# An LSTM recurrence with a residual: one VectorE instruction moved ahead of another in every time step

## The chip, the cores and the metric

The kernel runs on one core of a Trainium2 chip. The metric is the device time of one execution in microseconds (us). TensorE (PE) does the matmuls, VectorE (DVE) and ScalarE (ACT) the elementwise work; each of them takes its instructions in the order in which the program wrote them, and they wait for one another through semaphores.

## The reference

Four sequences of 512 steps with 256 features run through an LSTM with 256 hidden units; the input is added to its output. The initial hidden state is `cond_1024`, the initial cell state is zero.

```python
xW = einsum('ntd,dk->tnk', x, Wx) + b          # x (4, 512, 256), Wx (256, 1024)
def step(carry, xw_t):                         # 512 times, one after the other
    prev_h, prev_c = carry                     # (4, 256) each
    a = xw_t + prev_h @ Wh                     # Wh (256, 1024)
    i, f, o = sigmoid(a[:, 0:256]), sigmoid(a[:, 256:512]), sigmoid(a[:, 512:768])
    g = tanh(a[:, 768:1024])
    next_c = f * prev_c + i * g
    next_h = o * tanh(next_c)
    return (next_h, next_c), next_h
out = x + hs                                   # hs: all next_h, (4, 512, 256), f32
```

## The kernel before

**Tiling.** All is f32. The 256 hidden units lie on the 128 partitions in two halves, `m` = 0 and 1 (`M` = 2), so that a tile of one half holds 128 partitions times 4 sequences (`N`). A step needs the whole hidden state, both halves, before any gate of it is complete. The kernel writes sigmoid as a tanh of half the argument, so ScalarE only ever computes tanh (and one copy).

**Staging.** Eight time steps make a chunk (`STEPS` = 8, `CHUNKS` = 64). Per chunk SyncE loads the next chunk's `x`, loads `x` again for the residual, and stores the finished rows. TensorE multiplies the next chunk's `x` with `Wx` at t = 4 and 5, VectorE adds the bias at t = 6 (`make_x_part`) and turns a part of it at t = 7 (`turn_x_part`), and at the end of t = 7 TensorE injects these products into the accumulators of the next chunk. The output rows of a chunk are turned back at t = 0 and added to `x` at t = 1 of the next one. `now` is the number of the step, which all semaphores of the recurrence count.

**One step, by engine.** On each engine the order is that of the program text.

- TensorE (`step` in the block of `@block.tensor`): it waits for `h_done[0]` and issues `rows(0, BA)`, `units(0, f_units[0])`, `rows(0, BB)`, which need only half 0 of the hidden state; then it waits for `h_done[1]` and issues `rows(1, BA)` (this ends `gates_done[BA]`), `units(1, ...)` (`f_done[0]`), `rows(1, BB)` (`gates_done[BB]`), the forget gate of half 1 (`f_done[1]`), the output gates (L431, `o_done`), and at most steps two matmuls that only keep the engine busy (`keep_busy`, L406). `BA` holds the gates i and g of half 0, `BB` those of half 1.
- VectorE (`step` in `@block.vector`): `turn(BA)` and `turn(BB)` (L325) transpose the i and g gates from PSUM into `a_bank` (PSUM) and `turned_b` (SBUF); `forget(m)` (L330) computes the forget product of half m from `tanh_f` and `half_d`, half of the old cell; `update(m)` (L336) is a scan that makes the new cell; `hidden(m)` (L343) makes half m of the new hidden state.
- ScalarE: for each half, `tanh_f` (L216) as soon as `f_done[m]` is there, then the tanh of the turned i and g gates (L222, waits for `gates_turned`); then for each half `tanh_o` (L225) and `tanh_c` (L227, waits for `cell_done[m]`), and last `half_d` (L228).

**Who waits for what around the change.** `turn(k)` waits for `gates_done[k]` of TensorE; `forget(m)` waits for `tanh_f_done[m]` of ScalarE; `update(m)` waits for `forgotten[m]` (VectorE's own) and `tanh_ig_done[m]` (ScalarE), two semaphores; `hidden(m)` waits for `tanh_done[m]`. In the block of TensorE, at t = 7, the injection of the next chunk also waits for `gates_turned` of both and `tanh_f_done` of both.

Of the kernel before, what the change touches and what calls it, by code (L numbers as in the profile page):

```python
# [5 lines left out]
def lstm_residual_kernel(nc: bass.Bass, x: bass.AP, cond: bass.AP, w_x: bass.AP, w_h: bass.AP, bias: bass.AP,  # L6
# [36 lines left out]
    with ctx:  # L43
# [87 lines left out]
        def h_at(m, t):  # L131

            at = (t % STEPS + 1) * WIN
            return h_pad[:, m, at:at + N]
# [96 lines left out]
        def _(dve):  # L231
# [19 lines left out]
            def make_x_part(chunk):  # L251
                dve.wait_ge(x_acc_done, chunk + 1)
                nc.vector.tensor_tensor(x_part[:], x_acc[:, 0:GC], bias_rows[:], ALU.add).then_inc(x_part_made, 1)

            def turn_x_part(chunk):
                dve.wait_ge(x_part_made, chunk + 1)
                nc.vector.transpose(x_part_units[:], x_part[:, UNIT_COLUMNS]).then_inc(x_part_turned, 1)
# [35 lines left out]
            def turn_back(chunk):  # L293

                for m in range(M):
                    dve.wait_ge(h_done[m], chunk * STEPS + (STEPS + 1))
                nc.vector.transpose(h_rows[:], h_pad[:, :, WIN:].rearrange("p m (t c) -> p m t c", c=WIN)[:, :, :, 0:N]
                                    ).then_inc(h_turned_back, 1)

            def residual(chunk):  # L300
                dve.wait_ge(h_turned_back, chunk + 1)

                dve.wait_ge(x_here_loaded, (chunk + 1) * (Q * DMA))
                nc.vector.scalar_tensor_tensor(out=y_rows[:], in0=h_rows[:], scalar=0.5, in1=x_here[:],
                                               op0=ALU.mult, op1=ALU.add).then_inc(y_made, 1)

            def step(chunk, t, first, ahead):
                now = chunk * STEPS + (t + 1)

                if not first and t == 0:  # L310
                    turn_back(chunk - 1)
                if not first and t == 1:
                    residual(chunk - 1)
                if ahead and t == 2:

                    dve.wait_ge(x_next_loaded, (chunk + 2) * (Q * DMA))
                    nc.vector.transpose(x_units[:], x_next[:]).then_inc(x_turned, 1)
                if ahead and t == X_PART_AT:
                    make_x_part(chunk + 1)
                if ahead and t == X_PART_AT + 1:  # L320
                    turn_x_part(chunk + 1)

                def turn(k):
                    dve.wait_ge(gates_done[k], now)
                    nc.vector.transpose(turned[k], gates[k][:, 0:W]).then_inc(gates_turned[k], 1)  # L325

                def forget(m):

                    dve.wait_ge(tanh_f_done[m], now)
                    nc.vector.scalar_tensor_tensor(out=scan_in[m][:, K * N + K - 1:2 * K * N:K], in0=tanh_f[:, m, :], scalar=1.0,  # L330
                                                   in1=half_d[:, m, :], op0=ALU.add, op1=ALU.mult).then_inc(forgotten[m], 1)

                def update(m):
                    dve.wait_ge(forgotten[m], now)
                    dve.wait_ge(tanh_ig_done[m], now)
                    nc.vector.tensor_tensor_scan(cell[:, m, :, :].rearrange("p n k -> p (n k)"), scan_in[m][:, 0:K * N],  # L336
                                                 scan_in[m][:, K * N:2 * K * N], 0.0, ALU.mult,
                                                 ALU.add).then_inc(cell_done[m], 1)

                def hidden(m):  # L340

                    dve.wait_ge(tanh_done[m], now)
                    nc.vector.scalar_tensor_tensor(out=h_at(m, t), in0=tanh_o[:, m, :], scalar=1.0,  # L343
                                                   in1=tanh_c[m], op0=ALU.add,
                                                   op1=ALU.mult).then_inc(h_done[m], 1)

                turn(BA)
                turn(BB)
                forget(0)
                update(0)  # L350
                forget(1)
                update(1)
                hidden(0)
                hidden(1)

            for t in range(STEPS):
                step(0, t, True, True)
            with dve.Fori(1, CHUNKS - 1) as k:
                for t in range(STEPS):
                    step(k, t, False, True)  # L360
            for t in range(STEPS):
                step(CHUNKS - 1, t, False, False)
# [142 lines left out]
```

## Time and profile before

| | us |
|---|---|
| time, median of 3 runs | 1054.75 |
| the 3 runs | 1052.39, 1063.25, 1054.75 |
| the profiled execution's own time | 1052.39 |
| its span in the trace | 1050.3 |
| PE busy | 1029.1 |
| DVE busy | 697.8 |
| ACT busy | 620.2 |

The span runs from the first to the last instruction of the program in the trace. Busy time is the time in which at least one instruction of an engine was under way; instructions of one engine overlap, and the ends of matmuls are modelled in the trace, so that a busy TensorE is not one at its peak. A step is one period of the recurrence: 512 of them lie one behind the other in the span.

### The profile page before, as it was taken

How to read it: one execution, taken by the hardware profiler on the slowest of the kernel's cores; microseconds unless marked ns; L12 is line 12 of the kernel's file. 1: busy time of each engine (PE TensorE's matmuls, PEld its weight loads, DVE VectorE, ACT ScalarE, POOL GpSimd, SP SyncE). 2: the span in 40 equal slices, each digit the busy share in tenths (PEclk: the TensorE clock that was granted, in tenths of full speed). 3: DMA queues.
4: the chain of work that ended last, by engine and by line, in shares of the span. 5: the costliest groups of instructions: out<-in, count | busy, mean ns of one | idle time of the engine just before them, and what ended most of it. 6: DMA issues, size and time to landing. Idle time of an engine off the chain costs nothing.

```text
span 1050.3 us, 105684 instructions
## 1 busy us (share of the span) xinstructions
PE 1029.1 (98%) x45316; PEld 835.7 (80%) x45316; DVE 697.8 (66%) x4453; ACT 620.2 (59%) x4610; POOL 0.7 (0%) x6
## 2 busy tenths in 40 slices
PE   5999999999999999999999999999999999999997
PEld 4888887888888887888888878888888878888885
DVE  4566666666666666666666666666666666666664
ACT  2466666556666666566666665566666665666664
POOL 0000000000000000000000000000000000000000
PEclk9999999999999999999999999999999999999999
DMA  3000000000000000000000000000000000000000
GB/s 91 5 7 7 6 6 7 6 6 7 6 6 6 6 6 6 6 7 6 6 7 6 6 7 6 6 7 6 6 7 6 6 7 6 6 7 6 6 6 7
DMA packets 32111, 8.76 MB, mean 8 GB/s; under 512 B 31584, under 2 KB 31584, under 8 KB 32096
## 3 DMA queue, kind: packets, MB, share of 16 engines
q1 hardware_dynamic: 31488, 8.41, 3.7%
q8 instruction: 11, 0.18, 0.1%
q10 hardware_dynamic: 608, 0.14, 0.1%
q14 instruction: 4, 0.03, 0.0%
HBM read 6.43 MB, written 2.10 MB: 8 GB/s over the span
## 4 chain that ended last, share of the span: by engine, by line
PE 98%; SPq 1%; issue 0%; DMA 0%; DVE 0%; ACT 0%; DVEq 0%
PE gates L414 28%; PE o_units L431 27%; PE x_acc L406 19%; PE f_units L423 12%; PE x_acc L372 7%; PE gates L380 2%; PE o_units L394 2%; PE f_units L387 1%; SPq L151 1%; DMA wh_raw<-in_L_cond_Wh_dram 0%; SPq L155 0%; DVE wh L237 0%; ACT scan_both L222 0%; DVE wh L234 0%; DVE a_bank L325 0%
## 5 line engine op out<-in xcount | busy, mean ns | idle before, releaser
L414 PEld LDWEIGHTS gates<-wh,h_pad 128*32 128x32 f32 x16384 | 333.1, 111 | 172.2 <-DVE h_pad L343 157.5
L414 PE MATMUL gates<-wh,h_pad 128*32 128x64 f32 x16384 | 425.6, 227 | 1.3 <-DVE h_pad L290 0.9
L216 ACT ACTIVATE tanh_f<-f_units 128x4 f32<-128x4 f32 x1024 | 175.1, 171 | 369.3 <-PE f_units L423 369.3
L423 PE MATMUL f_units<-h_pad,wh 128*32 128x4 f32 x16384 | 368.3, 173 | 0.7 <-issue 0.7
L423 PEld LDWEIGHTS f_units<-h_pad,wh 128*32 128x32 f32 x16384 | 329.1, 111 | 0.7 <-issue 0.7
L431 PE MATMUL o_units<-h_pad,wh_o 128*64 128x4 f32 x8192 | 327.1, 202 | 0.7 <-issue 0.7
L431 PEld LDWEIGHTS o_units<-h_pad,wh_o 128*64 128x64 f32 x8192 | 283.9, 139 | 8.7 <-issue 0.7
L325 DVE STREAM_TRANSPOSE a_bank<-gates 128x64 f32<-128x64 f32 x512 | 136.0, 266 | 163.8 <-PE gates L414 153.1
L406 PE MATMUL x_acc<-wh,zeros 128*32 128x256 f32 x772 | 240.3, 393 | 0.0
L336 DVE TENSOR_TENSOR_SCAN cell<-scan_both 128x12 f32<-128x12 f32 x1024 | 187.0, 183 | 68.0
L225 ACT ACTIVATE tanh_o<-o_units 128x4 f32<-128x4 f32 x1024 | 169.6, 166 | 12.8 <-PE o_units L431 4.5
L330 DVE SCALAR_TENSOR_TENSOR scan_both<-tanh_f,half_d 128x4 f32<-128x4 f32 x1024 | 137.4, 134 | 0.5 <-ACT tanh_f L216 0.5
L343 DVE SCALAR_TENSOR_TENSOR h_pad<-tanh_o,tanh_c 128x4 f32<-128x4 f32 x512 | 83.9, 164 | 74.7 <-ACT tanh_c L227 22.1
L325 DVE STREAM_TRANSPOSE turned_b<-gates 128x64 f32<-128x64 f32 x512 | 128.1, 250 | 0.5
L222 ACT ACTIVATE scan_both<-turned_b 128x8 f32<-128x8 f32 x512 | 108.8, 213 | 0.0
L227 ACT ACTIVATE tanh_c<-cell 128x4 f32<-128x4 f32 x512 | 105.6, 206 | 4.5
L222 ACT ACTIVATE scan_both<-a_bank 128x8 f32<-128x8 f32 x512 | 92.5, 181 | 17.0
L227 ACT ACTIVATE a_bank<-cell 128x4 f32<-128x4 f32 x512 | 91.0, 178 | 17.2
L228 ACT ACTIVATE half_d<-cell 128x8 f32<-128x8 f32 x512 | 101.1, 197 | 0.0
L372 PE MATMUL x_acc<-wx,x_units 128*32 128x256 f32 x1024 | 83.3, 399 | 9.3 <-DVE x_units L273 9.3
L343 DVE SCALAR_TENSOR_TENSOR h_pad<-tanh_o,a_bank 128x4 f32<-128x4 f32 x512 | 81.2, 159 | 5.7 <-ACT a_bank L227 2.1
L406 PEld LDWEIGHTS x_acc<-wh,zeros 128*32 128x32 f32 x772 | 53.8, 109 | 5.8
(42 smaller groups left out, 258.3 us busy)
## 6 DMA issues: line engine op xcount, KB each, us to landing
x_next<-in_x_dram SPq DMA_DIRECT2D x256, 8.0 KB
x_here<-in_x_dram SPq DMA_DIRECT2D x256, 8.0 KB
out_dram<-y_rows SPq DMA_DIRECT2D x256, 8.0 KB
wx_raw<-in_L_cond_Wx_dram SPq DMA_DIRECT2D x8, 128.0 KB, 3.5
wh_raw<-in_L_cond_Wh_dram SPq DMA_DIRECT2D x8, 128.0 KB, 2.9
bias_raw<-in_L_cond_b_dram ACTq DMA_DIRECT2D x4, 32.0 KB, 3.1
h_rows<-in_cond_dram ACTq DMA_DIRECT2D x4, 1.0 KB
```

The costliest lines, as they stand in the source:

```text
L216: nc.scalar.activation(tanh_f[:, m, :], f_units[m][:, t * N:(t + 1) * N], ACT.Tanh).then_inc(tanh_f_done[m], 1)
L222: nc.scalar.activation(ig, of_step(AB[m], t), ACT.Tanh).then_inc(tanh_ig_done[m], 1)
L225: nc.scalar.activation(tanh_o[:, m, :], o_units[m][:, t * N:(t + 1) * N], ACT.Tanh).then_inc(o_tanh_done, 1)
L227: nc.scalar.activation(tanh_c[m], cell[:, m, :, K - 1], ACT.Tanh, scale=0.5).then_inc(tanh_done[m], 1)
L325: nc.vector.transpose(turned[k], gates[k][:, 0:W]).then_inc(gates_turned[k], 1)
L336: nc.vector.tensor_tensor_scan(cell[:, m, :, :].rearrange("p n k -> p (n k)"), scan_in[m][:, 0:K * N], scan_in[m][:, K * N:2 * K * N], 0.0 ...
L343: nc.vector.scalar_tensor_tensor(out=h_at(m, t), in0=tanh_o[:, m, :], scalar=1.0, in1=tanh_c[m], op0=ALU.add, op1=ALU.mult).then_inc(h_don ...
L372: last = nc.tensor.matmul(x_acc[q * R:(q + 1) * R, 0:GC], x_units[:, b * R:(b + 1) * R], wx[:, b, q, :], start=b == 0, stop=b == M - 1, ti ...
L406: nc.tensor.matmul(x_acc[0:R, GC:2 * GC], zeros[:], wh[:, 0, 0, :], start=False, stop=True, tile_position=(0, 0), skip_group_check=True)
L414: last = nc.tensor.matmul(gates[k][q * R:(q + 1) * R, columns], h_stationary(b, t), wh[:, b, q, k * W + columns.start:k * W + columns.stop ...
L423: last = nc.tensor.matmul(bank[q * R:(q + 1) * R, t * N:(t + 1) * N], wh[:, b, q, at:at + R], h_at(b, t - 1), start=False, stop=b == M - 1 ...
L431: last = nc.tensor.matmul(o_units[m][p * 2 * R:(p + 1) * 2 * R, t * N:(t + 1) * N], wh_o[:, b, m, p * 2 * R:(p + 1) * 2 * R], h_at(b, t - ...
```

## The change

In every step VectorE's first three instructions are put in another order: `forget(0)` is issued between `turn(BA)` and `turn(BB)`, and no longer behind both. What the instructions compute, their tiles and their semaphores stay as they are; the blocks of the other engines are unchanged.

```diff
@@ -345,8 +345,8 @@
                                                    op1=ALU.mult).then_inc(h_done[m], 1)
 
                 turn(BA)
+                forget(0)
                 turn(BB)
-                forget(0)
                 update(0)
                 forget(1)
                 update(1)
```

## Rows read from the trace of the kernel before

**Rows 1.** The page, part 1: busy time, share of the span, instructions of each engine.

```profile
PE 1029.1 (98%) x45316; PEld 835.7 (80%) x45316; DVE 697.8 (66%) x4453; ACT 620.2 (59%) x4610; POOL 0.7 (0%) x6
```

**Rows 2.** The view of waits: who waited for whom, total us, times, longest.

```profile
PEld gates L414 <- DVE h_pad L343: 157.5, 441, 0.4
DVE a_bank L325 <- PE gates L414: 153.1, 409, 1.6
```

**Rows 3.** The timeline of a t = 2 step: start us, us, engine, instruction, idle before.

```profile
508.00 0.27 DVE L325 STREAM_TRANSPOSE a_bank<-gates 128x64 f32<-128x64 f32 x1 [0.28 <-PE gates L414]
508.09 0.17 ACT L216 ACTIVATE tanh_f<-f_units 128x4 f32<-128x4 f32 x1 [0.65 <-PE f_units L423]
...
508.19 0.25 DVE L325 STREAM_TRANSPOSE turned_b<-gates 128x64 f32<-128x64 f32 x1
508.30 0.18 ACT L222 ACTIVATE scan_both<-a_bank 128x8 f32<-128x8 f32 x1
508.36 0.12 DVE L330 SCALAR_TENSOR_TENSOR scan_both<-tanh_f,half_d 128x4 f32<-128x4 f32 x1
...
508.47 0.21 ACT L222 ACTIVATE scan_both<-turned_b 128x8 f32<-128x8 f32 x1
508.58 0.18 DVE L336 TENSOR_TENSOR_SCAN cell<-scan_both 128x12 f32<-128x12 f32 x1
508.59 0.17 ACT L225 ACTIVATE tanh_o<-o_units 128x4 f32<-128x4 f32 x1
508.68 0.14 DVE L330 SCALAR_TENSOR_TENSOR scan_both<-tanh_f,half_d 128x4 f32<-128x4 f32 x1
...
508.80 0.18 ACT L227 ACTIVATE a_bank<-cell 128x4 f32<-128x4 f32 x1
508.86 0.18 DVE L336 TENSOR_TENSOR_SCAN cell<-scan_both 128x12 f32<-128x12 f32 x1
...
509.01 0.16 DVE L343 SCALAR_TENSOR_TENSOR h_pad<-tanh_o,a_bank 128x4 f32<-128x4 f32 x1
509.08 0.21 ACT L227 ACTIVATE tanh_c<-cell 128x4 f32<-128x4 f32 x1
...
509.22 0.16 PEld L414 LDWEIGHTS gates<-wh,h_pad 128*32 128x32 f32 x8 [0.39 <-DVE h_pad L343]
...
509.32 0.16 DVE L343 SCALAR_TENSOR_TENSOR h_pad<-tanh_o,tanh_c 128x4 f32<-128x4 f32 x1
...
509.39 0.30 PEld L414 LDWEIGHTS gates<-wh,h_pad 128*32 128x32 f32 x16
...
509.92 0.27 DVE L325 STREAM_TRANSPOSE a_bank<-gates 128x64 f32<-128x64 f32 x1 [0.44 <-PE gates L414]
```

**Rows 4.** The timeline, end of t = 6: `hidden(1)` and the transpose behind it.

```profile
501.19 0.16 DVE L343 SCALAR_TENSOR_TENSOR h_pad<-tanh_o,tanh_c 128x4 f32<-128x4 f32 x1
...
501.27 0.31 DVE L257 STREAM_TRANSPOSE x_part_units<-x_part 128x128 f32<-128x128 f32 x1
```

**Rows 5.** The timeline, end of t = 7 and the start of the next t = 0.

```profile
503.11 0.16 DVE L343 SCALAR_TENSOR_TENSOR h_pad<-tanh_o,tanh_c 128x4 f32<-128x4 f32 x1 [0.15 <-ACT tanh_c L227]
...
504.02 0.27 DVE L325 STREAM_TRANSPOSE a_bank<-gates 128x64 f32<-128x64 f32 x1
```

**Rows 6.** The timeline, t = 0 (from 504.02) and the start of t = 1.

```profile
505.13 0.20 ACT L227 ACTIVATE tanh_c<-cell 128x4 f32<-128x4 f32 x1
...
505.37 0.16 DVE L343 SCALAR_TENSOR_TENSOR h_pad<-tanh_o,tanh_c 128x4 f32<-128x4 f32 x1
...
506.05 0.27 DVE L325 STREAM_TRANSPOSE a_bank<-gates 128x64 f32<-128x64 f32 x1 [0.35 <-PE gates L414]
```

**Rows 7.** VectorE's timeline, chunk 0: `turn(BA)` of two steps that follow each other.

```profile
20.30 0.27 DVE L325 STREAM_TRANSPOSE a_bank<-gates 128x64 f32<-128x64 f32 x1 [1.31 <-PE gates L414]
...
23.48 0.27 DVE L325 STREAM_TRANSPOSE a_bank<-gates 128x64 f32<-128x64 f32 x1 [1.16 <-PE gates L414]
```

**Rows 8.** Busy by stretch: us, PE, PEld, DVE, ACT, POOL, granted clock, DMA share, GB/s.

```profile
100.00:1000.00 900.00, 898.67 (x40157) 728.93 (x40161) 611.74 (x3913) 547.17 (x4081) 0.00 (x0) 1.00 0.03 6
```

## Prediction

> **What bounds the kernel now.** I read the page's busy times first, then the waits, then the timeline of single steps. The page says that TensorE is busy for 98% of the span [rows 1]; taken alone that would make it the bound, and the change does not touch it. The waits say otherwise: 441 times TensorE's weight loads waited for a hidden state of VectorE, 157.5 us in all, and 409 times VectorE's first transpose waited for TensorE's gates, 153.1 us [rows 2]. Two engines that wait for each other in turn are a loop: the bound is the latency of one step, from `turn(BA)` to the next `turn(BA)`, 1.92 us [rows 3].
>
> The timeline of one step shows the loop's links. I count from the start of `turn(BA)`, 508.00 in [rows 3]; the rows are rounded to 0.01 us. `tanh_f` of half 0 starts at 0.09, `turn(BB)` at 0.19, the i and g tanh of half 0 at 0.30, `forget(0)` at 0.36, the i and g tanh of half 1 at 0.47, `update(0)` at 0.58, `forget(1)` at 0.68, `tanh_c` of half 0 at 0.80, `update(1)` at 0.86, `hidden(0)` at 1.01, `tanh_c` of half 1 at 1.08, `hidden(1)` at 1.32, the next `turn(BA)` at 1.92.
>
> Which half ends last at TensorE? `hidden(0)` ends at 1.17 and the loads start at 1.22, 0.05 later. Between 1.22 and 1.39 it loads two groups of eight, `rows(0, BA)` and `units(0, ...)`, so a group takes some 0.085. The 16 loads at 1.39 are two groups more, `rows(0, BB)` and `rows(1, BA)`, and the latter could start at about 1.475. But `hidden(1)` ends at 1.48, and with the same 0.05 its loads come at 1.53. So TensorE stands for some 0.06 us waiting for half 1, and it is half 1's chain that sets the step: `turn(BB)`, i and g tanh, `update(1)`, `tanh_c`, `hidden(1)`, `rows(1, BA)`.
>
> Where does that chain have room? `update(1)` needs two things. `forget(1)` ends at 0.82, and the scan starts at 0.86, 0.04 behind it. The i and g tanh of half 1 ends at 0.68. How soon could a scan follow such a tanh? Half 0 tells: that tanh ends at 0.48 and `update(0)` starts at 0.58, so 0.10 behind it. By this `update(1)` could start at 0.78. The turned gates of half 1 thus arrive 0.08 us before they are needed. That is all the room that `turn(BB)` has.
>
> **The change part by part.** Nothing is added or removed: 512 times `forget(0)` changes places with `turn(BB)`.
>
> *When `forget(0)` can start now.* It waits for `tanh_f`, which ends at 0.09 + 0.17 = 0.26. From the end of a ScalarE instruction to a waiting VectorE instruction it takes 0.03: `tanh_c` of half 0 ends at 0.98 and `hidden(0)` starts at 1.01, for half 1 it is 1.29 and 1.32 [rows 3]. So `forget(0)` starts at 0.29 instead of 0.36. It gains 0.07, which is worth nothing: `update(0)` stays at 0.58, because the i and g tanh of half 0 ends at 0.48 as before. VectorE is free for it too, since `turn(BB)` holds the engine for 0.17 (0.19 to 0.36) and 0.38 + 0.17 is 0.55.
>
> *When `turn(BB)` can start now.* It is queued behind an instruction that waits, though its own input has long been there (before, it started 0.19 behind `turn(BA)` with no idle time, that is, as soon as VectorE would take it). No row shows a `forget` with a PSUM transpose behind it. The nearest row is `hidden(1)`, the same kind of instruction on 4 columns, with a transpose 0.08 behind it [rows 4]; that is the value that I take. Above it lies 0.15, the whole instruction and the 0.03 of a hand-over. Below nothing is possible but a start with `forget(0)` itself. So `turn(BB)` starts at 0.29 + 0.08 = 0.37, or 0.38 with the rounding of the rows, instead of 0.19: 0.19 later.
>
> A rule of the skill speaks for the high end here. The rows show that VectorE's next instruction starts while the last one is still under way: `turn(BB)` 0.19 behind a transpose that takes 0.27, `forget(1)` 0.10 behind a scan that takes 0.18 [rows 3]. The Trainium skill, "VectorE: DVE Perf Modes", section "The DRAIN you can't avoid", says that the next operation does not start until the pipe is empty. The page itself lets some instructions start earlier, and the overlap in these rows is of that kind. By the rule the sum would be the 1119 us of the second rival below, by the row it is the 1096 us worked out here.
>
> *What is late then.* The i and g tanh of half 1 moves from 0.47 to 0.66 and ends at 0.87. `update(1)` follows it by 0.10: 0.97 instead of 0.86. Of the 0.19 the room takes 0.08, and 0.11 to 0.12 us is left; I take 0.115. `tanh_c`, `hidden(1)` and `rows(1, BA)` have nothing else to wait for, so they all move by this.
>
> Half 0 is hit too, through ScalarE's order: `tanh_o` of half 0 stands behind the late i and g tanh. It started 0.12 after that one (0.47, 0.59); at 0.66 + 0.12 = 0.78 it still leaves `tanh_c` of half 0 free at about 0.85 instead of 0.80, so `hidden(0)` comes 0.05 later. TensorE's half 0 work then ends at about 1.52, before half 1 arrives at 1.53 + 0.115. So this costs nothing.
>
> *Which steps pay.* A step in which something else holds TensorE has room. I measure it from `hidden(1)` to the next `turn(BA)`: 1.92 − 1.32 = 0.60 in [rows 3]. At t = 7 it is 504.02 − 503.11 = 0.91 [rows 5]: TensorE is behind with the injections, there is 0.31 of room, and the step costs nothing more. At t = 0 it is 506.05 − 505.37 = 0.68, so 0.08 of room, and `tanh_c` of half 1, at 1.11 there [rows 6], would move only to 0.97 + 0.18 + 0.03 = 1.18, by 0.07: nothing to 0.02 is left, I take 0.01. The other six, t = 1 to 6, pay 0.115. In chunk 0 a step takes 3.18 us, and VectorE stood idle for 1.16 and 1.31 us before `turn(BA)` [rows 7]; TensorE sets those steps, and they cost nothing.
>
> *The sum.* (6 × 0.115 + 0.01) = 0.70 us per chunk, times 63 chunks: 44.1 us. The profiled execution took 1052.4 us, 2.4 less than the median of the runs. 1052.4 + 44.1 = 1096.5, so I predict 1096 us, 1.04 of before.
>
> **The rivals.**
>
> *No change.* TensorE is the bound, as its 98% say [rows 1], and a later half 1 is hidden. For it speaks only that `keep_busy` fills its gaps. Against it: the waits of [rows 2], and the 0.60 from `hidden(1)` to the next transpose, which holds no idle time. Half 1 would have to arrive more than 0.115 us before TensorE needs it. Time: 1052.
>
> *VectorE starts nothing before `forget(0)` has ended.* Then `turn(BB)` starts at 0.29 + 0.15 = 0.44, 0.25 later; less the room of 0.08 that is 0.17 for each of six steps, and at t = 0 0.07 + 0.06 − 0.08 = 0.05. (6 × 0.17 + 0.05) × 63 = 67 us: 1119. The overlaps in [rows 3, 4] speak against it.
>
> *Faster.* `forget(0)` ends at 0.48 in [rows 3], at the same time as the tanh of half 0. If it is `forget(0)` that holds `update(0)`, then `update(0)` could go at 0.55 instead of 0.58, `forget(1)` and `update(1)` with it. That is worth 0.03 × 6 × 63 = 11 us: 1041. It needs the gates of half 1 at 0.83 − 0.10 = 0.73, so `turn(BB)` no later than 0.24, and for this `forget(0)` at 0.16. Its input ends at 0.26, so I don't believe it.
>
> *The clock.* TensorE's granted clock is 1.00, the level of 2.4 GHz, from 100 to 1000 us [rows 8]. With the change it waits 0.05 us longer for half 0 and some 0.07 longer for half 1 in each step. If the clock fell to 1.2 GHz for a while, a step would cost what it does in chunk 0, if those are such steps: 3.18 instead of 1.92, 1.26 us more. Ten more such steps make 13 us; half of the run so would end near 1350. The present waits of 0.39 a step did not bring it about, and a tenth more hardly will.
>
> **How the numbers follow.** The forecast 0.81; no change 0.06; VectorE without overlap 0.06; faster 0.02; clock 0.05. The forecast's own range: low, `update(1)` 0.11 later and t = 5 and t = 1, which are somewhat longer than 1.92, giving back up to 0.09 between them, (0.66 − 0.09) × 63 = 36, so 1088; high, `turn(BB)` 0.11 behind `forget(0)`, that is 0.145 later in `update(1)`, (6 × 0.145 + 0.03) × 63 = 57, so 1109. A few more or fewer slow steps at the start, as the runs of before differ by 11 us, widen it to 1084 and 1113. It holds some 0.8. One per cent is about what a measurement of this kernel can tell from no change: slower by more than 1% is 0.92, within 1% 0.06, faster 0.02.
>
> **What would show it.** In the changed trace VectorE's order in a t = 2 step is `turn(BA)`, `forget(0)` at 0.29 to 0.30 with a short idle time behind `tanh_f` before it, `turn(BB)` at 0.37 to 0.40, `update(0)` still at 0.58, `forget(1)` at 0.68, `update(1)` at 0.97 to 1.00, now with idle time before it, `hidden(1)` at 1.43, the next `turn(BA)` at 2.03 to 2.04. VectorE's busy time hardly changes. At t = 7 the 0.91 from `hidden(1)` to the next step should shrink to about 0.80, at t = 0 the step should keep its 2.03. The prediction is wrong if `turn(BB)` starts earlier than 0.30, if `update(1)` follows its tanh by much less than 0.10, or if the time from `hidden(1)` to the next `turn(BA)` shrinks below 0.60.

## The result, and the profile after

| | before, us | changed, us |
|---|---|---|
| median of 4 runs each | 1059.0 | 1096.9 |
| lowest of them | 1052.4 | 1090.1 |
| the profiled execution's own time | 1052.4 | 1088.7 |
| its span in the trace | 1050.3 | 1086.7 |

The changed kernel is slower: 1.034 times the time before, with a 95% interval of 1.023 to 1.045. One of the four changed runs, 1109.1 us, was in a slower state (over 1.5% above the fastest) and is left out of this factor, which is why it is not 1096.9 / 1059.0. The forecast was 1096 us and a factor of 1.04. The median lies on the forecast partly by luck: the sum was made against the profiled execution and gave 44.1 us more than its 1052.4, and the profiled executions differ by 36.3 us.

The busy times, part 1 of the page after, against [rows 1]:

```profile
PE 1065.7 (98%) x45316; PEld 839.5 (77%) x45316; DVE 700.0 (64%) x4453; ACT 610.9 (56%) x4610; POOL 0.7 (0%) x6
```

TensorE is "busy" for 98% of both spans, though it has exactly the same work in a longer one: 1065.7 us against 1029.1. With the same 45316 matmuls its busy time grew by 36.6 us, so that time holds waiting too, and the share of 98% is no sign of a bound. VectorE's busy time grew by 2 us only. So the time did not go into work. One row of the view of waits of the changed kernel, with the columns of [rows 2]:

```profile
DVE h_pad L343 <- ACT tanh_c L227: 108.3, 509, 0.3
```

In 509 cases `hidden` now waits for ScalarE's `tanh_c`, 108.3 us in all, where the old kernel had 138 cases and 22.1 us. This overstates what was added, as the view leaves out short waits: in [rows 3] `hidden(1)` starts 0.15 us behind the end of `hidden(0)` and no idle time is noted, now it is 0.22. The timeline of a t = 2 step of the changed kernel, with the columns of [rows 3], shows where it begins:

```profile
508.05 0.27 DVE L325 STREAM_TRANSPOSE a_bank<-gates 128x64 f32<-128x64 f32 x1 [0.25 <-PE gates L414]
...
508.35 0.17 DVE L330 SCALAR_TENSOR_TENSOR scan_both<-tanh_f,half_d 128x4 f32<-128x4 f32 x1
...
508.43 0.24 DVE L325 STREAM_TRANSPOSE turned_b<-gates 128x64 f32<-128x64 f32 x1
508.63 0.18 DVE L336 TENSOR_TENSOR_SCAN cell<-scan_both 128x12 f32<-128x12 f32 x1
508.71 0.21 ACT L222 ACTIVATE scan_both<-turned_b 128x8 f32<-128x8 f32 x1
...
509.02 0.18 DVE L336 TENSOR_TENSOR_SCAN cell<-scan_both 128x12 f32<-128x12 f32 x1
509.12 0.14 DVE L343 SCALAR_TENSOR_TENSOR h_pad<-tanh_o,a_bank 128x4 f32<-128x4 f32 x1
...
509.48 0.16 DVE L343 SCALAR_TENSOR_TENSOR h_pad<-tanh_o,tanh_c 128x4 f32<-128x4 f32 x1 [0.22 <-ACT tanh_c L227]
...
510.08 0.27 DVE L325 STREAM_TRANSPOSE a_bank<-gates 128x64 f32<-128x64 f32 x1 [0.44 <-PE gates L414]
```

From the start of `turn(BA)`: `forget(0)` 0.30, `turn(BB)` 0.38, `update(0)` 0.58, i and g tanh of half 1 0.66, `update(1)` 0.97, `hidden(0)` 1.07, `hidden(1)` 1.43, next `turn(BA)` 2.03. `update(0)` did not move; `update(1)` moved from 0.86 to 0.97, and `tanh_c` of half 1 (now at 1.19), `hidden(1)` and the next step behind it by the same 0.11; `hidden(0)` moved by 0.06 only. From `hidden(1)` to the next `turn(BA)` it is 0.60, as before.

Which steps pay is seen in VectorE's timeline over a whole chunk, `turn(BA)` only. First the changed kernel, t = 0 to the next t = 0, with the starts of t = 2, 3 and 4 left out:

```profile
503.99 0.27 DVE L325 STREAM_TRANSPOSE a_bank<-gates 128x64 f32<-128x64 f32 x1
506.03 0.27 DVE L325 STREAM_TRANSPOSE a_bank<-gates 128x64 f32<-128x64 f32 x1 [0.28 <-PE gates L414]
...
514.15 0.27 DVE L325 STREAM_TRANSPOSE a_bank<-gates 128x64 f32<-128x64 f32 x1 [0.44 <-PE gates L414]
516.18 0.27 DVE L325 STREAM_TRANSPOSE a_bank<-gates 128x64 f32<-128x64 f32 x1
518.21 0.27 DVE L325 STREAM_TRANSPOSE a_bank<-gates 128x64 f32<-128x64 f32 x1 [0.22 <-PE gates L414]
520.43 0.27 DVE L325 STREAM_TRANSPOSE a_bank<-gates 128x64 f32<-128x64 f32 x1
```

And the kernel before, t = 5 to the next t = 0 of the chunk that began at 504.02:

```profile
513.76 0.27 DVE L325 STREAM_TRANSPOSE a_bank<-gates 128x64 f32<-128x64 f32 x1 [0.44 <-PE gates L414]
515.74 0.27 DVE L325 STREAM_TRANSPOSE a_bank<-gates 128x64 f32<-128x64 f32 x1
517.66 0.27 DVE L325 STREAM_TRANSPOSE a_bank<-gates 128x64 f32<-128x64 f32 x1 [0.22 <-PE gates L414]
...
519.88 0.27 DVE L325 STREAM_TRANSPOSE a_bank<-gates 128x64 f32<-128x64 f32 x1
```

A chunk took 519.88 − 504.02 = 15.86 us and now takes 520.43 − 503.99 = 16.44: 0.58 more, times 63 chunks 36.5 us, which is the 36.3 us of the profiled executions. t = 0 (2.03 and 2.04) and t = 7 (2.22 and 2.22) cost nothing more. t = 5 took 1.98 before and takes 2.03 now: it pays 0.05, not 0.11. Over the whole trace, chunks 1 to 62 took 984.6 us and now take 1019.8, which is 35.2 more, or 0.57 a chunk; 1.2 us of the difference of the spans lie in the last chunk and what follows it.

### The profile page after: what moved, and what is told of

Read it like the earlier page. It is cut to its first block, busy times and chain, and to the rows that moved or that the text cites. A ratio compares the mean times of both kernels' runs of the same rounds, so it can differ in the third digit from the quotient of the medians.

```text
span 1086.7 us, 105684 instructions
## 1 busy us (share of the span) xinstructions
PE 1065.7 (98%) x45316; PEld 839.5 (77%) x45316; DVE 700.0 (64%) x4453; ACT 610.9 (56%) x4610; POOL 0.7 (0%) x6
## 4 chain that ended last, share of the span: by engine, by line
PE 98%; SPq 1%; issue 0%; DMA 0%; DVE 0%; ACT 0%; DVEq 0%
PE gates L414 30%; PE o_units L431 26%; PE x_acc L406 18%; PE f_units L423 11%; PE x_acc L372 7%; PE gates L380 2%; PE o_units L394 2%; PE f_units L387 1%; SPq L151 1%; DMA wh_raw<-in_L_cond_Wh_dram 0%; SPq L155 0%; DVE wh L237 0%; DVE wh L234 0%; DVE h_rows L297 0%; DVE y_rows L304 0%
## 5 line engine op out<-in xcount | busy, mean ns | idle before, releaser
L414 PEld LDWEIGHTS gates<-wh,h_pad 128*32 128x32 f32 x16384 | 340.3, 111 | 204.6 <-DVE h_pad L343 181.7
L414 PE MATMUL gates<-wh,h_pad 128*32 128x64 f32 x16384 | 451.5, 227 | 1.4 <-DVE h_pad L290 0.9
L423 PE MATMUL f_units<-h_pad,wh 128*32 128x4 f32 x16384 | 362.5, 172 | 0.8 <-issue 0.8
L423 PEld LDWEIGHTS f_units<-h_pad,wh 128*32 128x32 f32 x16384 | 323.5, 111 | 0.9 <-issue 0.9
L330 DVE SCALAR_TENSOR_TENSOR scan_both<-tanh_f,half_d 128x4 f32<-128x4 f32 x1024 | 160.4, 157 | 17.1 <-ACT tanh_f L216 0.7
L225 ACT ACTIVATE tanh_o<-o_units 128x4 f32<-128x4 f32 x1024 | 163.5, 162 | 4.3 <-PE o_units L431 3.4
L343 DVE SCALAR_TENSOR_TENSOR h_pad<-tanh_o,tanh_c 128x4 f32<-128x4 f32 x512 | 83.6, 163 | 108.6 <-ACT tanh_c L227 108.3
L325 DVE STREAM_TRANSPOSE turned_b<-gates 128x64 f32<-128x64 f32 x512 | 124.3, 243 | 0.0
L227 ACT ACTIVATE a_bank<-cell 128x4 f32<-128x4 f32 x512 | 87.6, 171 | 0.0
L343 DVE SCALAR_TENSOR_TENSOR h_pad<-tanh_o,a_bank 128x4 f32<-128x4 f32 x512 | 73.3, 143 | 2.5 <-ACT a_bank L227 1.7
```

The costliest lines, as they stand in the source:

```text
L225: nc.scalar.activation(tanh_o[:, m, :], o_units[m][:, t * N:(t + 1) * N], ACT.Tanh).then_inc(o_tanh_done, 1)
L227: nc.scalar.activation(tanh_c[m], cell[:, m, :, K - 1], ACT.Tanh, scale=0.5).then_inc(tanh_done[m], 1)
L414: last = nc.tensor.matmul(gates[k][q * R:(q + 1) * R, columns], h_stationary(b, t), wh[:, b, q, k * W + columns.start:k * W + columns.stop ...
L423: last = nc.tensor.matmul(bank[q * R:(q + 1) * R, t * N:(t + 1) * N], wh[:, b, q, at:at + R], h_at(b, t - 1), start=False, stop=b == M - 1 ...
```

## The experiments

The times of one kernel scatter from run to run (19 runs of the kernel before lay between 1051.4 and 1086.2 us); the last section shows where from. The verdicts below therefore rest on the length of one t = 2 step, which repeats to 0.01 us within a trace, and the ratio is given beside it. The kernels with one and two extra tanh, and with one and two fillers before `hidden(0)`, ran twice each and have no ratio. All offsets count from the start of `turn(BA)`.

**One more instruction between the transposes.** The old order.

```diff
                 turn(BA)
+                nc.vector.scalar_tensor_tensor(out=filler[:, 0, :], in0=zeros[:, 0:N], scalar=1.0,
+                                               in1=zeros[:, N:2 * N], op0=ALU.add, op1=ALU.mult)
                 turn(BB)
```

> The old order, with one more VectorE instruction of forget's kind and size (128x4, on constants, no wait) between turn(BA) and turn(BB); its result is used nowhere. Theory (turn(BB) has 0.08 us of room, and the change costs because turn(BB) stands behind an instruction that waits): turn(BB) starts at 0.27 instead of 0.19, the turned gates still reach update(1) in time; only forget(0), now at 0.44, ends late enough to push update(0) by about 0.02. Step 1.92 to 1.95 us, in all 0 to 10 us over before. Rival (it is the mere presence of another instruction between the two transposes that costs): as after the change, step 2.03 us, +36 us. Rival (there is no room, every delay of turn(BB) is paid): step 2.00 us, +30 us.

VectorE's and ScalarE's timeline of the step:

```profile
507.82 0.27 DVE L326 STREAM_TRANSPOSE a_bank<-gates 128x64 f32<-128x64 f32 x1 [0.28 <-PE gates L417]
...
507.99 0.15 DVE L349 SCALAR_TENSOR_TENSOR filler<-zeros 128x4 f32<-128x4 f32 x1
508.03 0.24 DVE L326 STREAM_TRANSPOSE turned_b<-gates 128x64 f32<-128x64 f32 x1
...
508.68 0.18 DVE L337 TENSOR_TENSOR_SCAN cell<-scan_both 128x12 f32<-128x12 f32 x1
...
509.74 0.27 DVE L326 STREAM_TRANSPOSE a_bank<-gates 128x64 f32<-128x64 f32 x1 [0.44 <-PE gates L417]
```

The step is 1.92 us, the ratio 0.998 (0.993 to 1.004): no change. The presence of an instruction there costs nothing. The size of my dose was wrong: the filler pushed `turn(BB)` from 0.19 only to 0.21, as `turn(BB)` started 0.04 behind it, and the tanh of half 1 from 0.47 to 0.49. So this run says little about the room.

**The wait alone.** The old order; `turn(BB)` also waits for what `forget(0)` waits for.

```diff
                 turn(BA)
+                dve.wait_ge(tanh_f_done[0], now)
                 turn(BB)
                 forget(0)
```

> The old order of instructions; only turn(BB) also waits for the tanh of half 0's forget gate, the semaphore that forget(0) waits for. Theory (the wait in front of turn(BB) costs, not the instruction put there): turn(BB) starts at 0.29 to 0.36, forget(0) 0.17 behind it, update(1) at 0.95 to 0.98, step 2.00 to 2.04 us, 30 to 42 us over before, about what the change cost. Rival (the time of an extra instruction ahead of turn(BB) costs): nothing takes VectorE's time here, step 1.92 us, no change.

```profile
523.92 0.27 DVE L325 STREAM_TRANSPOSE a_bank<-gates 128x64 f32<-128x64 f32 x1 [0.25 <-PE gates L415]
...
524.22 0.25 DVE L325 STREAM_TRANSPOSE turned_b<-gates 128x64 f32<-128x64 f32 x1
...
524.39 0.12 DVE L330 SCALAR_TENSOR_TENSOR scan_both<-tanh_f,half_d 128x4 f32<-128x4 f32 x1
...
524.50 0.21 ACT L222 ACTIVATE scan_both<-turned_b 128x8 f32<-128x8 f32 x1
524.54 0.18 DVE L336 TENSOR_TENSOR_SCAN cell<-scan_both 128x12 f32<-128x12 f32 x1
...
524.82 0.18 DVE L336 TENSOR_TENSOR_SCAN cell<-scan_both 128x12 f32<-128x12 f32 x1
...
525.88 0.27 DVE L325 STREAM_TRANSPOSE a_bank<-gates 128x64 f32<-128x64 f32 x1 [0.44 <-PE gates L415]
```

The step grows to 1.96 us, the ratio to 1.011 (1.005 to 1.018), clear of no change but under 2%. So a wait alone costs something, and the rival falls. But it is 0.04 us, half of what I expected at the least, and this run does not isolate the delay of `turn(BB)`, because the old order also holds `forget(0)` back behind it: `forget(0)` starts at 0.47 instead of 0.36 and `update(0)` at 0.62 instead of 0.58, which in the changed kernel it does not. `update(1)` stands 0.28 behind `update(0)`, as before the change, while by its tanh (0.58, ending at 0.79, and 0.10) it could have started at 0.89. So it is the late `forget(0)` that sets the step here, and the late tanh alone would have given 0.01 us less. What the run does show is how long the wait lasts: `turn(BB)` starts at 0.30, 0.11 late; in the changed kernel it starts at 0.38. The change's 0.19 are thus two terms: 0.11 of waiting and 0.08 that `forget(0)` itself takes of VectorE's queue behind it.

**How late may the gates of half 1 be?** VectorE's order is the old one; ScalarE gets one or two extra tanh ahead of the one that reads `turned_b` (n = 1 and n = 2).

```diff
+                        if m == 1:
+                            for i in range(n):
+                                nc.scalar.activation(filler[:, i, :], zeros[:, 0:N], ACT.Tanh)
                         act.wait_ge(gates_turned[AB[m]], now)
```

> The kernel before, with one extra ScalarE tanh (128x4, on zeros, no wait, result unused) ahead of the i and g tanh of half 1; VectorE is untouched. The i and g tanh of half 1 starts at 0.54 to 0.56 instead of 0.47. Theory (the turned gates of half 1 have 0.08 us of room): step 1.92 to 1.93 us. Rival (no room): step 1.99 to 2.01 us.

With one, the tanh starts at 0.52, `update(1)` at 0.86 as before and the step is 1.92 us:

```profile
507.41 0.27 DVE L329 STREAM_TRANSPOSE a_bank<-gates 128x64 f32<-128x64 f32 x1 [0.28 <-PE gates L418]
...
507.93 0.21 ACT L226 ACTIVATE scan_both<-turned_b 128x8 f32<-128x8 f32 x1
...
508.27 0.18 DVE L340 TENSOR_TENSOR_SCAN cell<-scan_both 128x12 f32<-128x12 f32 x1
...
509.33 0.27 DVE L329 STREAM_TRANSPOSE a_bank<-gates 128x64 f32<-128x64 f32 x1 [0.44 <-PE gates L418]
```

> The same with two such ScalarE instructions: the i and g tanh of half 1 starts at 0.65 to 0.67, as late as in the changed kernel (0.654), while VectorE's order is the old one and no VectorE instruction waits longer than before. Theory (the change costs through the lateness of this tanh alone): update(1) at 0.97, step 2.03 us, as after the change, about 36 us over before in the same state. Rival (part of the cost lies in VectorE's queue itself): step clearly below 2.03.

With two:

```profile
534.35 0.27 DVE L329 STREAM_TRANSPOSE a_bank<-gates 128x64 f32<-128x64 f32 x1 [0.25 <-PE gates L418]
...
534.97 0.21 ACT L226 ACTIVATE scan_both<-turned_b 128x8 f32<-128x8 f32 x1
...
535.28 0.18 DVE L340 TENSOR_TENSOR_SCAN cell<-scan_both 128x12 f32<-128x12 f32 x1
...
536.35 0.27 DVE L329 STREAM_TRANSPOSE a_bank<-gates 128x64 f32<-128x64 f32 x1 [0.44 <-PE gates L418]
```

The tanh starts at 0.62, less late than I expected, `update(1)` at 0.93, and the step is 2.00 us. Taken by the letter the run falls to the rival ("clearly below 2.03"); but the dose was smaller too, and the cost is what the room of 0.08 leaves of it. The run also brought larger doses that I had not planned: at t = 5 and t = 6 this tanh starts at 0.77 and 0.70, and the steps take 2.13 and 2.07 us, so that a whole chunk takes 16.4 us, as in the changed kernel. How dose and cost go together is seen best beside the next run.

**The changed kernel with one instruction more.** The filler of the first experiment, now between `forget(0)` and `turn(BB)`.

```diff
                 turn(BA)
                 forget(0)
+                nc.vector.scalar_tensor_tensor(out=filler[:, 0, :], in0=zeros[:, 0:N], scalar=1.0,
+                                               in1=zeros[:, N:2 * N], op0=ALU.add, op1=ALU.mult)
                 turn(BB)
```

> The changed order, with the same extra instruction (no wait, result unused) between forget(0) and turn(BB). Theory: the room of 0.08 us is used up by the change, so the further 0.08 us by which turn(BB) is later is paid in full: turn(BB) at 0.46, update(1) at 1.05, step 2.11 us at t = 1 to 6, 0.08 x 6 x 63 = 30 us over the changed kernel, 66 us over before. Rival (half 0 or TensorE sets the step after the change): step stays at 2.03, 0 to 5 us over the changed kernel.

`turn(BB)` starts at 0.45, the tanh at 0.73, `update(1)` at 1.04, the step is 2.11 us; the ratio is 1.063 (1.052 to 1.073). Here the same instruction that cost nothing in the old order costs 0.07 to 0.08 us a step, about what it adds to the start of `turn(BB)` (0.07). The five kernels and the one before in one table (us):

| kernel | tanh of half 1 starts | `update(1)` | step |
|---|---|---|---|
| before | 0.47 | 0.86 | 1.92 |
| filler, old order | 0.49 | 0.86 | 1.92 |
| one extra tanh | 0.52 | 0.86 | 1.92 |
| two extra tanh | 0.62 | 0.93 | 2.00 |
| changed | 0.66 | 0.97 | 2.03 |
| changed and filler | 0.73 | 1.04 | 2.11 |

Up to 0.52 lateness is free; from 0.62 on each 0.01 us costs 0.01 us, whichever engine caused it (the steps t = 5 and 6 with two extra tanh lie on the same line), and the line meets 1.92 at about 0.54 to 0.55, which is 0.47 plus the predicted room of 0.08. With VectorE's order untouched, lateness of this tanh alone thus costs what the line says, so it is enough to explain the change.

**Is half 0 a part of the cost?** First the changed kernel with `tanh_o` of half 0 ahead of the i and g tanh of half 1:

```diff
                         nc.scalar.activation(tanh_f[:, m, :], ...).then_inc(tanh_f_done[m], 1)
+                        if m == 1:
+                            tanh_output(0)      # wait for o_done[0], tanh_o of half 0
                         act.wait_ge(gates_turned[AB[m]], now)
```

> The changed kernel, with ScalarE's tanh_o of half 0 moved ahead of the i and g tanh of half 1, so that the late gates of half 1 no longer hold up half 0. Theory (half 1 alone sets the step): tanh_c of half 0 is back at about 0.80 and hidden(0) at 1.01, update(1) stays at 0.97, step 2.03 us, within 4 us of the changed kernel. Rival (the 0.05 us by which hidden(0) came late is a part of the cost): step 1.98 us, 19 us less than the changed kernel.

```profile
532.24 0.27 DVE L332 STREAM_TRANSPOSE a_bank<-gates 128x64 f32<-128x64 f32 x1 [0.25 <-PE gates L421]
...
533.03 0.18 ACT L234 ACTIVATE a_bank<-cell 128x4 f32<-128x4 f32 x1
...
533.21 0.18 DVE L343 TENSOR_TENSOR_SCAN cell<-scan_both 128x12 f32<-128x12 f32 x1
533.31 0.14 DVE L350 SCALAR_TENSOR_TENSOR h_pad<-tanh_o,a_bank 128x4 f32<-128x4 f32 x1
```

`tanh_c` of half 0 is back at 0.79, but `hidden(0)` stays at 1.07: it is queued on VectorE behind `update(1)`, now at 0.97, and starts 0.10 behind it. So the run did not make half 0 early. The step is 2.03 us, as the theory said, but it can't decide. The ratio is 1.051 (1.040 to 1.061) and a chunk takes 0.25 us more than in the changed kernel, as ScalarE now waits for the output gates at t = 0, where TensorE injects them late; that step takes 2.25 us.

Then the kernel before, with one or two fillers between `update(1)` and `hidden(0)`:

```diff
                 update(1)
+                # the filler, once or twice
                 hidden(0)
```

> The kernel before, with one extra VectorE instruction (128x4, on constants, no wait, result unused) between update(1) and hidden(0), so that only half 0 of the hidden state comes later, by 0.03 to 0.07 us. Theory (TensorE works on half 0 before half 1 arrives and has 0.06 us to spare there): step stays at 1.92 to 1.93 us. Rival (the lateness of hidden(0), 0.06 us in the changed kernel, is a part of what the change cost): step 1.95 to 1.98 us.

One filler moved `hidden(0)` by 0.01 us only, and the step by nothing: it tells nothing.

> The same with two such instructions, hidden(0) 0.11 to 0.15 us later than before. Theory: beyond the 0.06 us that half 0 has to spare at TensorE, so now it costs: step 1.97 to 2.01 us. Rival (half 0 never matters): step 1.92.

```profile
519.95 0.27 DVE L326 STREAM_TRANSPOSE a_bank<-gates 128x64 f32<-128x64 f32 x1 [0.30 <-PE gates L419]
...
521.05 0.15 DVE L344 SCALAR_TENSOR_TENSOR h_pad<-tanh_o,a_bank 128x4 f32<-128x4 f32 x1
...
521.93 0.27 DVE L326 STREAM_TRANSPOSE a_bank<-gates 128x64 f32<-128x64 f32 x1 [0.49 <-PE gates L419]
```

With two, `hidden(0)` comes at 1.10 instead of 1.01, `hidden(1)` stays at 1.32, and the step is 1.98 us (1.97 in its neighbours). So half 0 does matter beyond some point: 0.09 of lateness costs 0.05, its room is 0.03 to 0.04 us and not the 0.06 that I had read. In the changed kernel `hidden(0)` is 0.06 late while `hidden(1)` is 0.11 late, and the room grows by these 0.11; by this sum half 0 stays inside it, and its lateness is free there. No run of the changed kernel had an early half 0, so this is worked out and not shown.

**What are the 0.10 us between a tanh and the scan?** The prediction took them from one row. `update(m)` waits for two semaphores. The next pair of kernels writes the two waits in the other order, in the changed kernel and in the one before.

```diff
-                    dve.wait_ge(forgotten[m], now)
                     dve.wait_ge(tanh_ig_done[m], now)
+                    dve.wait_ge(forgotten[m], now)
```

> The changed kernel, with the two waits of update(m) written in the other order: first for the i and g tanh, then for forget. Theory (a second semaphore costs the scan about 0.06 us when the one waited for on its own comes last; a single one only 0.04): if the order in the text decides which is on its own, update(1) follows the late tanh by 0.04 instead of 0.10, update(1) at about 0.90, step 1.97 us, 0.06 x 6 x 63 = 23 us less than the changed kernel. Rival (0.10 is what it takes from ScalarE to a scan, whatever the waits): step 2.03, no change.

`update(1)` comes at 0.91, the step is 1.97 us, the ratio 1.023 (1.012 to 1.034). The step is as expected; a chunk gains 0.23 us against the changed kernel, 14 us in all and not 23, since the steps t = 5 and t = 7 gain little or lose.

> The kernel before, with the same exchange of update(m)'s two waits. Theory of the two semaphores: in the old order update(1) is held by forget(1), which then is the one waited for on its own, so that update(1) comes at about 0.92 instead of 0.86: step 1.98, 23 us over before. Rival (0.10 belongs to the hand-over from ScalarE): no change, step 1.92.

`update(1)` comes at 0.93 and the step is 1.99 us, the ratio 1.045 (1.036 to 1.053). The ratio rests on two runs, 1082.8 and 1097.4 us, that lie as far apart as the scatter; by its step (1.99 against 2.03) and its chunk (16.35 against 16.44 us) this kernel is slower than the one before and a little faster than the changed one. A pair of lines whose order does not matter to what is computed moves the step by 0.06 us down in one kernel and 0.07 up in the other, by which of the two inputs comes last.

The second pair removes one wait: `forget(m)` and the i and g tanh of half m count up one common semaphore.

```diff
-                    dve.wait_ge(forgotten[m], now)
-                    dve.wait_ge(tanh_ig_done[m], now)
+                    dve.wait_ge(scan_ready[m], 2 * now)
```

> The kernel before, with forget(m) and the i and g tanh counting up one common semaphore per half, and update(m) waiting only for that one. Theory of the two semaphores: update(0) at 0.52 instead of 0.58, forget(1) and update(1) 0.06 earlier too, step 1.86 us, 23 us less than before; this would beat both kernels. Rival (0.10 is the hand-over from ScalarE): no change.

```profile
511.87 0.27 DVE L324 STREAM_TRANSPOSE a_bank<-gates 128x64 f32<-128x64 f32 x1 [0.32 <-PE gates L412]
...
512.16 0.18 ACT L221 ACTIVATE scan_both<-a_bank 128x8 f32<-128x8 f32 x1
...
512.38 0.18 DVE L334 TENSOR_TENSOR_SCAN cell<-scan_both 128x12 f32<-128x12 f32 x1
...
512.66 0.18 DVE L334 TENSOR_TENSOR_SCAN cell<-scan_both 128x12 f32<-128x12 f32 x1
...
513.72 0.27 DVE L324 STREAM_TRANSPOSE a_bank<-gates 128x64 f32<-128x64 f32 x1 [0.44 <-PE gates L412]
```

The tanh of half 0 ends at 512.34 and the scan starts 0.04 behind it instead of 0.10; both scans come 0.07 earlier and the step is 1.85 us. The ratio is 0.991 (0.985 to 0.996): this kernel beats both, though the one before by less than the 2% that the t = 2 step promised, since the other steps of a chunk gain less or lose: t = 1, 3 and 4 take 1.93, 1.89 and 1.88 us, and t = 6 and t = 7 even grow, from 1.92 to 1.96 and from 2.22 to 2.24. What holds those is open.

> The changed kernel with the same single semaphore per half. Theory: update(1) is held by the late i and g tanh alone and follows it by 0.04, so at 0.90; step 1.96, about 25 us less than the changed kernel and 13 to 15 us over before; against the kernel before with a single semaphore the order of the change now costs 0.04 + 0.06 = 0.10 us a step, 36 us. Rival: no change from the changed kernel, step 2.03.

`update(1)` at 0.89, the step 1.95 us, the ratio 1.013 (1.002 to 1.024). Against the previous kernel the order of the change costs 0.10 us in the t = 2 step, as expected. Over a chunk it costs 0.37 us (16.02 against 15.65), 23 us in all and not the expected 36, because in the previous kernel other steps than t = 2 gained less. So with one semaphore too the changed order is the slower one, though by less than the 36 us between the changed kernel and the one before.

## Why the prediction was right, and where it was not

The mechanism and the direction were as predicted, and one term of the sum was not. The chain and its order: `forget(0)` at 0.30, `turn(BB)` at 0.38, the tanh of half 1 at 0.66, `update(1)` at 0.97, with a forecast of 0.29, 0.38, 0.66 and 0.97. That a transpose starts 0.08 behind the small instruction, a value taken from another instruction [rows 4], held. The Trainium skill, "VectorE: DVE Perf Modes", section "The DRAIN you can't avoid", would have had `turn(BB)` wait for the end of `forget(0)`; it started 0.08 behind the start of an instruction that took 0.17, so the trace goes against that rule here and with what the page says of instructions that are not held. With it the second rival with its 1119 us is out. "No change" and "faster" are out by the result. The clock did not fall in the stretch of [rows 8]: it is granted at 1.00 from 100 to 1000 us in the changed kernel too. The 1350 us named for that rival do not come out of its own terms, as 256 steps at 1.26 us more are 323 us, or some 1375 us. Its price of a step, 3.18 us, is borne out in the last section.

The step that missed is "Which steps pay". I put all of t = 1 to 6 at 0.115 and t = 0 at 0.01: 0.70 us a chunk. Measured are 0.58. The longer steps t = 1 (1.95 before) and t = 5 (1.98) had 0.03 and 0.05 us of other delay in them, which the later half 1 swallowed: they take 2.03 now, like their neighbours. The prediction allowed for that only in the low end of its range. Its own measure, the time from `hidden(1)` to the next `turn(BA)`, would have given it, but it was taken at t = 0, 2 and 7 only. Here it is for t = 1 and t = 5 of the kernel before, whose next `turn(BA)` are at 508.00 [rows 3] and 515.74:

```profile
507.37 0.16 DVE L343 SCALAR_TENSOR_TENSOR h_pad<-tanh_o,tanh_c 128x4 f32<-128x4 f32 x1
...
515.08 0.16 DVE L343 SCALAR_TENSOR_TENSOR h_pad<-tanh_o,tanh_c 128x4 f32<-128x4 f32 x1
```

It is 0.63 and 0.66 against the 0.60 of t = 2, so 0.03 and 0.06 us of room. With these, (4 × 0.11 + 0.08 + 0.05 + 0.01) gives the measured 0.58. The rest of the difference is rounding of the rows: 0.11 was the better reading than 0.115 for each paying step. What the delay at t = 1 and 5 is stays open; VectorE's own extra work is not it, as at t = 1 VectorE stood idle for 0.28 us before the next `turn(BA)` [rows 3] and at t = 5 for 0.15.

A second step was wrong without a price: half 0 is late by 0.06 because `hidden(0)` is queued behind `update(1)` on VectorE, not because of `tanh_o` on ScalarE, and the room of half 0 in the old kernel is 0.03 to 0.04 us, not 0.06.

The 0.10 us were rightly read, but not understood. They are not the way from ScalarE to a scan; it takes 0.04 with one semaphore. The rest belongs to the pair of waits in this order.

## What to carry to other kernels

In a loop of small instructions that hand over to each other, ask of each moved instruction not how long it takes but what it waits for, and what is queued behind it whose input has long been there; then find how much room that has before its reader, here 0.08 us against a delay of 0.19. Steps that are longer than their neighbours may have room of their own: measure, for every step of the period, the time from the last instruction that moves to the start of the next step, and take what is above the shortest off the sum. Where an instruction waits for two semaphores, try one that both producers count up, and both orders of the waits; here the one semaphore was worth 0.9%.

## What the runs showed that was not expected

**Two waits.** With the order of the text, "forget, then tanh", a scan follows a late tanh by 0.10 us and a late `forget` by 0.04 [rows 3]; with one common semaphore it is 0.04 behind either. In the exchanged order `update(1)` came 0.07 later in the old kernel.

**How close instructions follow on VectorE.** A 128x4 instruction on constants started 0.17 behind a transpose, and the next transpose 0.04 behind it, so that together they pushed `turn(BB)` by 0.02 to 0.03 us only. The same instruction behind `forget(0)` pushed it by 0.07.

**Where the scatter of the times comes from.** The steps of the first chunk take 3.18 us [rows 7]. In some executions this lasts for two or four chunks. The changed kernel with one semaphore, VectorE's timeline at the end of its fourth chunk:

```profile
112.71 0.27 DVE L324 STREAM_TRANSPOSE a_bank<-gates 128x64 f32<-128x64 f32 x1 [1.32 <-PE gates L412]
115.91 0.27 DVE L324 STREAM_TRANSPOSE a_bank<-gates 128x64 f32<-128x64 f32 x1 [0.32 <-PE gates L412]
```

And its matmuls by line, from 17 to 118 us and from 130 to 1000 us (behind the bar: us busy, mean ns of one):

```profile
L412 PE MATMUL gates<-wh,h_pad 128*32 128x64 f32 x966 | 48.4, 311 | 0.0
...
L412 PE MATMUL gates<-wh,h_pad 128*32 128x64 f32 x13920 | 362.0, 225 | 0.0
```

A matmul of the gates takes 311 ns early and 225 ns later. The view of stretches gives a granted clock of 1.00 for both, so by that record the early stretch is not slower. But the end of a run shows what the lower level looks like. In the kernel with the wait alone, the granted clock is 1.00 from 1050 to 1054 us, 0.79 from 1054 to 1058, where TensorE was busy for 3.21 of the 4 us, and 0.50, the level of 1.2 GHz, from there on. Its busy times by stretch, with the columns of [rows 8]:

```profile
1061.00:1071.00 10.00, 10.00 (x283) 8.99 (x274) 4.14 (x25) 4.21 (x28) 0.00 (x0) 0.50 0.02 4
```

There `turn(BA)` starts at 1058.04, 1061.22 and 1064.40, 3.18 us apart, and a matmul of the gates takes 311 ns. Both numbers are those of the first chunk. That the first chunks run at 1.2 GHz as well, whatever their clock record says, is an inference from these two numbers being the same. What lets the clock rise after one, two or four chunks is open.

A chunk of slow steps takes 26.6 us instead of 15.9, so each costs some 10.7 us, and the runs of one kernel do lie about such distances apart (1052, 1063 and 1064 us before). The end adds to the scatter: from the start of the last chunk to the end of the span it is 22.5 us in the kernel before and 27.3 in the one with one extra tanh, in whose last chunk the clock is 0.50 from 1035 us on. For a difference of a few per cent the length of a step in mid-run is the better measure.
